# A graph-transformer layer in one kernel: normalised rows kept in memory by the gate pass, the last base added by GpSimd there, and a new opening and last pass

## The chip, the cores and the metric

One core of a Trainium2 chip runs the whole layer as one program. The metric is the device time of an execution in microseconds (us), the median of several runs. The core has five engines with a stream of instructions each, and each works its stream in order: TensorE (PE, with PEld for its weight loads), VectorE (DVE), ScalarE (ACT), GpSimd (POOL) and SyncE (SP, which here only issues transfers). They wait for one another by semaphores that the program sets by hand.

## The reference

x is 6250 rows of 512 numbers, and there are 100000 edges, sorted by their target row. The layer is

```python
xn = layernorm(x)
x = x + segment_sum(edge_weight * xn[src], dst) @ Wg + bg      # graph part
      + mix(xn)                                                  # linear attention, 8 heads
x = x + ffn(layernorm(x))

# mix: q = elu(xn Wq + bq) + 1, k = elu(xn Wk + bk) + 1, v = xn Wv + bv
#      out = (q (k^T v)) / (q . sum of k) per head, then out @ Wp + bp
# ffn of z:
gh = relu(z @ gfc1_w.T + gfc1_b)
g = mean over rows of (gh @ gfc2_w.T + gfc2_b)                   # 8 gate values
W1m, b1m, W2m, b2m = W + sum over experts of g[e] * tv_W[e]      # merged weights
res = z + relu(z @ W1m.T + b1m) @ W2m.T + b2m
ffn = (res - mean(res)) * rsqrt(var(res) + 1e-5) * lng + lnb
```

The gate values are a mean over all rows, so the merged weights exist only when a pass over all of z is over.

## The kernel before

The rows are 49 tiles of 128. `acc`, which stays in SBUF, holds x and collects all that is added to it. Almost every product is done with split operands: a number is a high and a low 16-bit part, and three products of parts (high.high, high.low, low.high) make one of full width. So a value that enters a product costs ScalarE an instruction for the high part and VectorE one for the low part, ending in `...h` and `...l` or in index 0 and 1 of a tile. The scale of each weight is a power of two from the largest absolute value in it: VectorE reduces (`mx`), GpSimd takes the maximum over partitions (`mxa`), and a chain of small VectorE instructions (`powers`) makes the scale. Weights come in as f32 and are split by the same two engines.

The stages, in order:

- **Opening.** SyncE loads three weights (Wg, Wk, Wq) into `stage`, the biases, four tiles of x, the edge lists, and more of x. ScalarE and VectorE make the split weights.
- **Head pass.** One tick per tile: ScalarE writes the normalised rows twice, `xnb` (f32) and the high part in `xhl`; VectorE the low part; TensorE transposes both parts (`xtb`) and multiplies by Wg; ScalarE and VectorE split the result (`yb`). SyncE stores three tiles of 256 KB per tick, to `x_rows` (rows), `xt_rows` (transposed) and `y_rows` (product). The first ticks also hold VectorE's work on the edge lists (`edge_integers` and after).
- **Edge phase.** The program is written out slot by slot. In each slot GpSimd gathers rows of `y_rows` for a group of edges by four indirect transfers, TensorE multiplies them with `hots` (edge weights by position; the result is `part`) and places the sums with `plc`, and VectorE adds them to `acc`. From slot `K_FIRST` every 11 slots take six k tiles: TensorE makes k from `xta` (reloaded), ScalarE and VectorE its feature (`mb`, `kf`) and split it (`kh`, `kl`), and one or two slots later `m_product` adds the product of the tile's rows `xr` (reloaded from `x_rows`) and k. From slot `TURN` (89) follow seven slots that make the attention's matrix from Wv and Wp, and then the q tiles, one in two slots.
- **Tail opening and gate pass.** The gate weights G are made; then one tick per tile: statistics of `acc` (VectorE), `zn` and `zh` (ScalarE), `zl` (VectorE), transposes (`ztg`, stored to `zt_rows`), and the gate product, whose rectified sum over rows is taken by ScalarE (`gjunk`).
- **Weight merge.** Gate values, then tv_W1 on VectorE and tv_W2 (`tvW2`, 4 MB, loaded here) on TensorE.
- **Last pass.** Per quad of four tiles TensorE makes the hidden values from `xd` (reloaded `zt_rows`), ScalarE and VectorE split them (`hT`); per tile TensorE makes the product with W2m; ScalarE makes z again from `acc` (`zq`), VectorE `res` and its statistics; after a quad's statistics ScalarE normalises (`zr`), VectorE multiplies by the gains `lngb`, and GpSimd adds `acc`, to which it had added the bases `lnbb`. SyncE stores `ob`.

The loops of the passes are one function per engine and pass (`head_tick`, `tail_tick`, `out_tick`), called by `row_ticks`; `back(g, j, n)` is the tile n ticks ago. `at_least` waits for a semaphore with a computed value.

## Time and profile before

| | us |
|---|---|
| three runs | 1868.76, 1864.04, 1862.97 |
| their median | 1864.04 |
| the profiled execution, its own time | 1869.05 |
| its span, first to last instruction | 1867.1 |
| TensorE busy in the span | 1551.2 (83%) |
| VectorE busy | 1212.3 (65%) |
| ScalarE busy | 702.6 (38%) |
| GpSimd busy | 920.1 (49%) |

The mean granted clock of TensorE is 0.929 of 2.4 GHz. By the trace the stages lie about so: opening to 97 us, head pass to 238, edge phase with k tiles from 247 to 797, the turn to 830, q tiles to 1434, tail opening to 1461, gate pass to 1621, weight merge to 1663, last pass to the end. A share of the whole span is a mean over these; what bounds one of them is read from its own windows. GpSimd's transfers are issued by its own instructions and count as busy for the time of issuing.

### The profile page before, as it was taken

Reading aid. Unit: us, or ns where it says so; the run is one execution under the profiler, and the core shown is the slowest. Engines: PE = TensorE matmul, PEld = TensorE weight load, DVE = VectorE, ACT = ScalarE, POOL = GpSimd, SP = SyncE. Lnnn points to the kernel's source line nnn. Section 1 sums busy time; section 2 is a strip of 40 time slices with the busy share of each in tenths; the row PEclk is TensorE's granted clock in tenths of the full one; section 3 lists DMA queues with packets and bytes.
Section 4 is the critical chain, followed back from the end, with each engine's and each line's share of the span. In section 5 each row is a group of like instructions: output and inputs, shape, how many; then the busy total and the mean of one; then the engine's idle time right before and its main releaser. Section 6 shows DMA issues by size and latency. Waiting matters only on the chain.

```text
span 1867.1 us, 27602 instructions
## 1 busy us (share of the span) xinstructions
PE 1551.2 (83%) x8551; PEld 673.3 (36%) x8551; DVE 1212.3 (65%) x2230; ACT 702.6 (38%) x1098; POOL 920.1 (49%) x919
## 2 busy tenths in 40 slices
PE   0689969889889888788888888888887899888883
PEld 0345423333333333333333333333333444453331
DVE  7888734555554555446677666677667666458996
ACT  2266522232222322213333333333333577425554
POOL 3000056666666666746666666666663000016776
PEclk9899989999999999978999999999998899989997
DMA  5389777777777777746666666666674322323342
GB/s 181 130 297 323 275 240 227 224 234 224 233 228 226 230 227 230 209 120 199 199 198 197 199 196 197 198 200 196 196 216 140 142 79 79 127 99 108 135 138 81
DMA packets 149271, 353.64 MB, mean 189 GB/s; under 512 B 24773, under 2 KB 30551, under 8 KB 149155
## 3 DMA queue, kind: packets, MB, share of 16 engines
q0 software_dynamic: 62720, 205.57, 37.4%
q1 hardware_dynamic: 84926, 145.42, 23.0%
q8 instruction: 60, 0.98, 0.2%
q10 hardware_dynamic: 1509, 1.21, 0.2%
q14 instruction: 56, 0.46, 0.1%
HBM read 287.93 MB, written 65.38 MB: 189 GB/s over the span
## 4 chain that ended last, share of the span: by engine, by line
PE 47%; DVE 17%; issue 11%; another core or an unknown queue 11%; ACT 9%; DMA 3%; DVEq 1%; ACTq 0%; SPq 0%; POOL 0%; POOLq 0%
PE bank L1550 29%; PE bank L1633 6%; PE bank L1659 6%; PE bank L1649 4%; ACT mb L642 2%; ACT part L636 1%; DVE st L1058 1%; PE bank L1592 1%; DVE res L1511 1%; ACT qT L663 1%; DVE zr L1539 1%; DVE acc L1164 1%; DVE zl L1092 1%; DVE qk L1211 1%
## 5 line engine op out<-in xcount | busy, mean ns | idle before, releaser
L850 POOL DMA_INDIRECT rows<-y_rows,idxT x784 | 768.2, 980 | 598.4 <-issue 394.4
L1164 DVE SCALAR_TENSOR_TENSOR acc<-bank,maskt,acc 128x512 f32 x392 | 275.4, 744 | 164.6 <-remote 73.6
L642 ACT ACTIVATE mb<-bank,ones,ncols 128x512 f32<-128x512 f32 x98 | 76.3, 779 | 523.0 <-remote 309.4
L1659 PE MATMUL bank<-part,plc 128*128 128x512 f32 x392 | 215.2, 631 | 25.5 <-issue 14.1
L1550 PE MATMUL bank<-KVP,qT 128*128 128x512 f16 x588 | 167.2, 445 | 67.9 <-ACT qT L663 59.9
L1649 PE MATMUL bank<-rows,hots 128*32 128x512 f16 x2352 | 190.0, 404 | 25.1 <-issue 18.0
L636 ACT COPY part<-bank 128x512 f32<-128x512 f32 x196 | 112.9, 577 | 193.3 <-remote 112.4
L1550 PE MATMUL bank<-Wg,xtb 128*128 128x512 f16 x588 | 142.9, 396 | 25.0 <-DVE xtb L1103 24.8
L1550 PE MATMUL bank<-Wk,xta 128*128 128x512 f16 x588 | 146.9, 403 | 0.3 <-issue 0.3
L1550 PE MATMUL bank<-Wq,xta 128*128 128x512 f16 x588 | 136.5, 382 | 0.0
L1550 PE MATMUL bank<-ztg,G 128*128 128x512 f16 (+1 forms) x624 | 135.8, 370 | 0.0
L1633 PE MATMUL bank<-xr,kh 128*128 128x512 f16 x392 | 123.9, 399 | 13.2 <-DVE kl L1191 7.1
L1649 PEld LDWEIGHTS bank<-rows,hots 128*32 128x32 f16 x2352 | 76.0, 144 | 146.9 <-issue 128.8
L1550 PEld LDWEIGHTS bank<-KVP,qT 128*128 128x128 f16 x588 | 61.0, 111 | 169.3 <-ACT qT L663 76.3
L1205 DVE SCALAR_TENSOR_TENSOR kf<-bank,cols,mb 128x512 f32<-128x512 f32 x49 | 36.8, 751 | 122.0 <-ACT mb L645 86.0
L1184 DVE SCALAR_TENSOR_TENSOR kf<-bank,cols,mb 128x512 f32<-128x512 f32 x49 | 36.6, 747 | 119.2 <-ACT mb L645 98.9
...
L1659 PEld LDWEIGHTS bank<-part,plc 128*128 128x128 f32 x392 | 68.9, 195 | 82.7 <-issue 54.1
L891 POOL TENSOR_TENSOR ob<-zr,acc 128x512 f32<-128x512 f32 x49 | 63.1, 1289 | 54.8 <-DVE zr L1539 52.7
L1550 PEld LDWEIGHTS bank<-Wg,xtb 128*128 128x128 f16 x588 | 56.6, 101 | 91.9 <-DVE xtb L1103 19.0
L1550 PEld LDWEIGHTS bank<-Wk,xta 128*128 128x128 f16 x588 | 56.1, 102 | 78.9 <-issue 27.5
L1550 PE MATMUL bank<-xd,W1m 128*128 128x512 f16 (+1 forms) x312 | 71.4, 382 | 10.9 <-DMA xd<-zt_rows 7.2
...
## 6 DMA issues: line engine op xcount, KB each, us to landing
...
```

The source lines that it names most:

```text
L636: nc.scalar.copy(part32[:, s % 2, :], edge_bank(s)[:, :]).then_inc(part_kept, 1)
L642: nc.scalar.activation(mb[:, :], of[:, :], ACT.Relu, scale=ncols[:, col:col + 1], bias=ones[:, 0:1]).then_inc(f_min, 1)
L663: nc.scalar.copy(qT[:, t % 2], turned16(1)).then_inc(q_out, 1)
L850: pool.indirect_dma_start(out=rows[:, slot].rearrange("p a d -> p (a d)"), out_offset=None, in_=y_rows, in_offset=bass.IndirectOffsetOnAxi ...
L891: pool.tensor_tensor(ob[:, b, :], zr[:, b, :], flat(acc, t), ALU.add).then_inc(ob_made, 1)
L1164: nc.vector.scalar_tensor_tensor(out=flat(acc, tile + m), in0=placed_bank(s)[:, :], scalar=maskt[:, m, s:s + 1], in1=flat(acc, tile + m), ...
L1184: nc.vector.scalar_tensor_tensor(out=kf[:, b, :], in0=bank[5][:, :], scalar=cols[:, 1:2], in1=mb[:, :], op0=ALU.mult, op1=ALU.max).then_in ...
L1205: nc.vector.scalar_tensor_tensor(out=kf[:, 0, :], in0=q_bank(t)[:, :], scalar=cols[:, 2:3], in1=mb[:, :], op0=ALU.mult, op1=ALU.max).then_ ...
L1550: ins = nc.tensor.matmul(dest, lhs, rhs, start=(n == 0 and only), stop=(n == len(pairs) - 1), skip_group_check=not only)
L1633: ins = nc.tensor.matmul(bank[c][:, :], (kh, kl)[p][:, b, s], xr[:, b, q, :], start=isinstance(t, int) and t == 0 and i == 0, stop=isinsta ...
L1649: ins = nc.tensor.matmul(edge_bank(s)[W * i:W * i + W, :], hots[:, k, p, :, m + i], rows[:, K4 * (s % RING) + i, q, :], start=n == 0, stop ...
L1659: nc.tensor.matmul(placed_bank(s)[:, :], plc[:, s // WG % 3, s % WG, :], part32[:, s % 2, :], start=True, stop=True).then_inc(placed, 1)
```

## The change

- **Opening.** ScalarE's queue loads Wg alone; x tiles 0 to 3 come first on SyncE's queue, then the edge lists, x 4 to 7, the biases. Only Wg's scale is made ahead; its parts in tick 0. Wk and Wq are loaded by SyncE in tick `KQ_AT` (40) and reduced, scaled and split in ticks 42 to 48. GpSimd splits both of their biases. The seven transfers that pack the edge lists move from ScalarE's start to SyncE's tick 41. Wv is loaded after the head pass, Wp after the last k tile.
- **Rows.** `x_rows` is gone. In the edge phase SyncE loads x itself (`xraw`), ScalarE normalises it again (`x_again`, twice: f32 and high part), VectorE makes the low part (`x_lower`); `m_product` waits for that.
- **Gate.** gfc1_w is loaded early in the q tiles, its reduction and scale move to slots `TURN + 18` to `TURN + 28`.
- **Gate pass.** SyncE stores `zn` to `z_rows` (f32); ScalarE's `zn` of a tile waits for the store two tiles earlier. GpSimd adds `lnbb` to `acc` as soon as ScalarE has read the tile. Two of the eight experts of tv_W2 are loaded ahead of the pass, the rest behind it, and TensorE merges them pair by pair.
- **Last pass.** `zq` is loaded from `z_rows`. VectorE's `res` also gives the row's sum, VectorE makes the negative mean (`negm`), ScalarE squares the deviations with a sum (`dev2`), and five ticks later VectorE makes `cen` = (res - mean) * gains and `ob` = cen * rsr + acc. ScalarE's `zq` and `zr`, VectorE's statistics and GpSimd's part are gone.

```diff
@@ sync: opening, head, edge phase
-            for k, w in enumerate((gnn_w, Wk, Wq)):
-                sp.dma_start(stage[:, k], w.rearrange("(c p) n -> p c n", p=P)).then_inc(w_loaded[k], 16)
...
             for j in range(Q4):
                 load_x(0, j)
             load_edges()
             for j in range(Q4):
                 load_x(1, j)
+            load_biases()
...
-                    sp.dma_start(row_tile(x_rows, t), xhl[:, j % 4].rearrange("p a d -> p (a d)")
-                                 ).then_inc(x_kept[j % 4], 16)
+                if isinstance(g, int) and tile_at(g, j) == KQ_AT:
+                    for k, (dest, w) in enumerate(((Wkraw, Wk), (Wqraw, Wq))):
+                        sp.dma_start(dest[:, :, :], w.rearrange("(c p) n -> p c n", p=P)).then_inc(w_loaded[k + 1], 16)
+                if isinstance(g, int) and tile_at(g, j) == KQ_AT + 1:
+                    pack_edges()
...
-                at_least(sp, m_done, t - 1)
-                sp.dma_start(xr[:, b].rearrange("p a d -> p (a d)"), row_tile(x_rows, t)).then_inc(xr_in[b], 16)
+                at_least(sp, xr_high, 2 * (t - 1))
+                    sp.dma_start(xraw[:, b], row_tile(x[0:(T - 1) * P, :], t)).then_inc(xr_in[b], 16)
@@ scalar: edge phase
+            def x_again(t):
+                act.wait_ge(xr_in[b], 16 * (t // 2) + 16)
+                at_least(act, xr_low, t - 1)
+                at_least(act, m_done, t - 1)
+                for to in (xn32[:, b, :], xr[:, b, 0, :]):
+                    nc.scalar.activation(to, xraw[:, b, :], ACT.Identity, scale=rs[:, t:t + 1], bias=nb[:, t:t + 1]
+                                         ).then_inc(xr_high, 1)
...
-                for slot_of, after, work in ((k_slot, 1, k_feature), (q_slot, 1, q_feature), (k_slot, 2, k_higher),
+                for slot_of, after, work in ((k_slot, 1, k_feature), (k_slot, 1, x_again), (q_slot, 1, q_feature),
+                                             (k_slot, 2, k_higher), (q_slot, 2, q_higher)):
@@ vector: head, edge phase
+                if at == KQ_AT + 2:
+                    link(weight_largest(1, Wkraw))
+                if at == KQ_AT + 3:
+                    link(weight_largest(2, Wqraw))
+                if at == KQ_AT + 4:
+                    kq_scale()
+                if at == KQ_AT + 7:
+                    weight_low(1, Wk16, Wkraw, low_made)
+                if at == KQ_AT + 8:
+                    weight_low(2, Wq16, Wqraw, wq_low)
...
+                nc.vector.tensor_tensor(xr[:, b, 1, :], xn32[:, b, :], xr[:, b, 0, :], ALU.subtract).then_inc(xr_low, 1)
@@ gate pass: scalar, sync, gpsimd
+                if loop is tail:
+                    at_least(act, z_kept[b], 16 * half_at(g, j))
...
+            load_tv2(0)
+                    sp.dma_start(row_tile(z_rows, t), zn[:, b, :]).then_inc(z_kept[b], 16)
...
+                    pool.wait_ge(tail.high, 2 * t + 2)
+                    pool.tensor_tensor(flat(acc, t), flat(acc, t), lnbb[:, :], ALU.add).then_inc(based, 1)
@@ vector: weight merge
-            dve.wait_ge(gate_done, 3)
-            link(nc.vector.tensor_copy(b2f[:, :], bank[7][0:1, :]))
-            split(nc.vector, None, b2f, b216, None, link).then_inc(bias_split, 1)
             dve.wait_ge(w1_done, 1)
...
+            dve.wait_ge(gate_done, 3)
+            link(nc.vector.tensor_copy(b2f[:, :], bank[7][0:1, :]))
+            split(nc.vector, None, b2f, b216, None, link).then_inc(bias_split, 1)
@@ last pass: vector, scalar
-                                                   in1=zq[:, b, :], op0=ALU.mult, op1=ALU.add).then_inc(res_made, 1)
-                    nc.vector.bn_stats(st6[:, j % Q4, :], res[:, j, :]).then_inc(six_made, 1)
+                                                   in1=zq[:, b, :], op0=ALU.mult, op1=ALU.add,
+                                                   accum_out=rsum[:, j // Q4, j % Q4:j % Q4 + 1]).then_inc(res_made, 1)
...
+                    nc.vector.scalar_tensor_tensor(out=cen[:, :], in0=res[:, j5, :], scalar=negm[:, par5, i5:i5 + 1],
+                                                   in1=lngb[:, :], op0=ALU.add, op1=ALU.mult).then_inc(gained, 1)
...
+                    nc.vector.scalar_tensor_tensor(out=ob[:, b5, :], in0=cen[:, :], scalar=rsr[:, par5, i5:i5 + 1],
+                                                   in1=flat(acc, t5), op0=ALU.mult, op1=ALU.add).then_inc(ob_made, 1)
...
-                nc.vector.tensor_tensor(zr[:, b, :], zr[:, b, :], lngb[:, :], ALU.mult).then_inc(gained, 1)
+                    nc.scalar.activation(squares[:, :], res[:, j1, :], ACT.Square, bias=negm[:, par, i:i + 1],
+                                         accum_out=dev2[:, par, i:i + 1]).then_inc(squared, 1)
```

The instructions of ScalarE in the edge phase, where two k tiles fall into neighbouring slots, before: `mb` is the feature of a k tile (two instructions), `kh` the high part, `part` the copy of an edge group.

```order
L636 COPY part_146<-bank 128x512 [waits placed,partial_done]
L642 ACTIVATE mb<-bank,ones,ncols 128x512 [waits f_used,f_done]
L645 ACTIVATE mb<-mb 128x512 [waits f_min]
L636 COPY part_146<-bank 128x512 [waits placed,partial_done]
L642 ACTIVATE mb<-bank,ones,ncols 128x512 [waits f_used,f_done]
L645 ACTIVATE mb<-mb 128x512 [waits f_min]
L653 ACTIVATE kh<-kf,sc 128x512 [waits m_done,f_used]
L636 COPY part_146<-bank 128x512 [waits placed,partial_done]
L653 ACTIVATE kh<-kf,sc 128x512 [waits m_done,f_used]
```

The same place now.

```order
L687 COPY part_153<-bank 128x512 [waits placed,partial_done]
L693 ACTIVATE mb<-bank,ones,ncols 128x512 [waits f_used,f_done]
L696 ACTIVATE mb<-mb 128x512 [waits f_min]
L708 ACTIVATE xn_127<-xraw,nb,rs 128x512 [waits m_done,xr_low,xr_in0]
L708 ACTIVATE xr<-xraw,nb,rs 128x512
L687 COPY part_153<-bank 128x512 [waits placed,partial_done]
L693 ACTIVATE mb<-bank,ones,ncols 128x512 [waits f_used,f_done]
L696 ACTIVATE mb<-mb 128x512 [waits f_min]
L708 ACTIVATE xn_127<-xraw,nb,rs 128x512 [waits m_done,xr_low,xr_in1]
L708 ACTIVATE xr<-xraw,nb,rs 128x512
L714 ACTIVATE kh<-kf,sc 128x512 [waits m_done,f_used]
L687 COPY part_153<-bank 128x512 [waits placed,partial_done]
```

Between the two `mb` of the second tile and the `kh` of the first stand two more instructions, the second tile's rows.

SyncE's transfers at the start of the gate pass, before: the experts' tv_W1, and then the stores of the transposed tiles.

```order
L517 DMA tvW_156<-in_L_ffn_tv_W 128x2x512 [waits maxes_made,graw_turned]
L517 DMA tvW_156<-in_L_ffn_tv_W 128x2x512 x7
L525 DMA zt_rows<-ztg 128x1024 [waits tail_turned_out] x2
L525 DMA zt_rows<-ztg 128x1024 [waits tail_turned_kept0,tail_turned_out]
L525 DMA zt_rows<-ztg 128x1024 [waits tail_turned_kept1,tail_turned_out]
```

And now, with the first pair of tv_W2 and the stores of the normalised rows.

```order
L548 DMA tvW_163<-in_L_ffn_tv_W 128x2x512 [waits maxes_made,graw_turned]
L548 DMA tvW_163<-in_L_ffn_tv_W 128x2x512 x7
L552 DMA tvW_171<-in_L_ffn_tv_W 128x4x256 x2
L563 DMA z_rows<-zn 128x512 [waits tail_high] x2
L569 DMA zt_rows<-ztg 128x1024 [waits tail_turned_out]
L563 DMA z_rows<-zn 128x512 [waits tail_high,z_kept0]
L569 DMA zt_rows<-ztg 128x1024 [waits tail_turned_out]
L563 DMA z_rows<-zn 128x512 [waits tail_high,z_kept1]
```

Two loads and the first two stores of `zn` stand now between the experts and the first transposed tile, and from then on the two kinds of stores take turns.

VectorE in the last pass, two tiles of a quad before.

```order
L1497 ISA
L1498 SCALAR_TENSOR_TENSOR hT<-h_166,sc,hT 128x512 [waits h_out]
L1539 TENSOR_TENSOR zr<-zr,lngb 128x512 [waits zr_made]
L1508 REGISTER_ALU
L69 REGISTER_ALU [waits o_done,zq_made]
L1511 SCALAR_TENSOR_TENSOR res<-bank,cols,zq 128x512 [waits zr_made]
L1516 BN_STATS st_59<-res 128x6 [waits two_made,res_made]
L1497 REGISTER_ALU
L1498 SCALAR_TENSOR_TENSOR hT<-h_166,sc,hT 128x512 [waits h_out]
L1539 TENSOR_TENSOR zr<-zr,lngb 128x512 [waits zr_made]
```

And now.

```order
L1597 REGISTER_ALU [waits z_in1]
L1599 SCALAR_TENSOR_TENSOR res,rsum<-bank,cols,zq 128x512 [waits o_done]
L1610 SCALAR_TENSOR_TENSOR cen<-res,negm,lngb 128x512 [waits ob_made]
L1614 TENSOR_SCALAR negm<-rsum 128x1 [waits res_made]
L1617 REGISTER_ALU
L72 ISA [waits based,r_scale,gained]
L1622 ISA [waits out_kept0]
L1622 SCALAR_TENSOR_TENSOR ob<-cen,rsr,acc 128x512
L1595 ISA
L1597 REGISTER_ALU [waits z_in0]
```

The statistics and the product with `lngb` have gone, and `cen`, `negm` and `ob` have come in.

## Rows read from the trace of the kernel before

**Rows 1.** Windows: stretch, length, busy us (instructions) per engine, granted clock, DMA share, GB/s

```profile
core 0: us, PE busy (x) PEld busy (x) DVE busy (x) ACT busy (x) POOL busy (x), PEclk, DMA share, GB/s
100.00:200.00 100.00, 97.20 (x624) 50.66 (x623) 83.87 (x176) 67.11 (x101) 0.00 (x0) 1.00 0.92 323
300.00:780.00 480.00, 427.32 (x2253) 164.69 (x2253) 253.29 (x461) 137.51 (x215) 319.92 (x328) 0.96 0.75 227
1461.00:1621.00 160.00, 152.47 (x979) 76.88 (x976) 90.45 (x204) 106.27 (x195) 0.00 (x0) 0.99 0.20 74
1700.00:1840.00 140.00, 114.43 (x475) 43.30 (x475) 128.24 (x185) 83.94 (x125) 100.86 (x74) 0.95 0.38 131
```

**Rows 2.** Timeline of VectorE in the opening: start, length, instruction, idle before and releaser

```profile
15.60 2.29 DVE L938 TENSOR_REDUCE mx<-stage 128x1 f32<-128x2048 f32 x1 [2.37 <-DMA stage<-in_L_mix_Wq]
...
19.16 0.15 DVE L945 TENSOR_SCALAR mxa<-mxa 128x1 f32<-128x1 f32 x1 [0.57 <-POOL mxa L817]
...
39.48 1.29 DVE L1058 BATCH_NORM_STATS2 st<-acc 128x6 f32<-128x512 f32 x2
...
41.80 2.34 DVE L1110 SCALAR_TENSOR_TENSOR Wq<-stage,sc,Wq 128x2048 f16<-128x2048 f32 x1
```

**Rows 3.** Timeline of SyncE's queue in the opening

```profile
14.73 11.16 SPq L432 DMA_DIRECT2D srow<-in_dst  x1
25.94 3.11 SPq L437 DMA_DIRECT2D acc<-in_x  x5
```

**Rows 4.** Timeline between the head pass and the edge phase

```profile
238.24 0.58 SPq L474 DMA_DIRECT2D Wp<-in_L_mix_Wp  x1
...
247.49 0.58 PE L1550 MATMUL bank<-krows,ones 3*128 3x512 bf16 x1 [11.65 <-DMA xta<-xt_rows]
```

**Rows 5.** Timeline of the edge phase where two k tiles are neighbours

```profile
518.47 0.71 ACT L653 ACTIVATE kh<-kf,sc 128x512 f16<-128x512 f32 x1
...
520.01 0.98 PE L1633 MATMUL bank<-xr,kh 128*128 128x512 f16 x2 [2.13 <-DVE kl L1191]
```

**Rows 6.** Waits of TensorE, 262 to 797: us in total, times, longest

```profile
PE bank L1633 <- DVE kl L1191: 7.1, 4, 2.1
```

**Rows 7.** Timelines of the tail opening: SyncE's queue, ScalarE, TensorE

```profile
1440.49 6.88 SPq L517 DMA_DIRECT2D tvW<-in_L_ffn_tv_W  x8
...
1446.30 0.83 ACT L598 ACTIVATE zn<-acc,nb,rs 128x512 f32<-128x512 f32 x1
...
1461.47 4.80 PE L1550 MATMUL bank<-ztg,G 128*128 128x512 f16 x12
```

**Rows 8.** The tile zt_rows, 1440 to 1490: its stores from issue to landing

```profile
DMA to landing us min/median/max: 2.0/2.0/10.1
```

**Rows 9.** Timeline of GpSimd in the last pass: one addition

```profile
1753.73 1.27 POOL L891 TENSOR_TENSOR ob<-zr,acc 128x512 f32<-128x512 f32 x1 [0.78 <-DVE zr L1539]
```

**Rows 10.** Waits of TensorE in the gate pass, 1461 to 1621

```profile
PE bank L1592 <- DVE zl L1092: 7.2, 19, 0.7
```

**Rows 11.** Timeline of VectorE at the start of the gate pass

```profile
1468.67 0.69 DVE L1092 TENSOR_TENSOR zl<-zn,zh 128x512 f16<-128x512 f32 x1 [3.18 <-ACT zh L598]
```

**Rows 12.** VectorE's lines, 1700 to 1840: count, busy us, mean ns, idle before

```profile
L1539 DVE TENSOR_TENSOR zr<-zr,lngb 128x512 f32<-128x512 f32 x38 | 52.8, 1389 | 9.9 <-ACT zr L774 9.5
L1511 DVE SCALAR_TENSOR_TENSOR res<-bank,cols,zq 128x512 f32<-128x512 f32 x37 | 27.4, 740 | 0.0
...
L1498 DVE SCALAR_TENSOR_TENSOR hT<-h,sc,hT 128x512 f16<-128x512 f32 x18 | 13.8, 769 | 0.0
L1522 DVE SCALAR_TENSOR_TENSOR nbr<-var,rsr 128x4 f32<-128x4 f32 x9 | 10.7, 1187 | 0.3
```

**Rows 13.** Timelines of the weight merge: TensorE, then VectorE

```profile
1635.62 0.79 PE L1550 MATMUL bank<-ident,W2raw 128*128 128x128 f32 x2 [4.41 <-DMA tvW<-in_L_ffn_tv_W]
...
1641.89 0.41 DVE L403 CAST b<-b2f 1x512 bf16<-1x512 f32 x1
...
1650.73 1.66 DVE L1469 SCALAR_TENSOR_TENSOR W1m<-bank,sc,W1m 128x256 f16<-128x256 f32 x4 [0.98 <-ACT W1m L734]
...
1654.87 1.42 DVE L1478 TENSOR_REDUCE mx<-bank 128x1 f32<-128x512 f32 x2 [1.97 <-PE bank L1550]
```

403 lines of the change are left out of this document (228 added, 175 removed).

## The prediction

> **What bounds the kernel now.** I read the busy time of each engine by stage first, because no engine bounds the whole program. The head pass is TensorE's, 97.2 of 100 us, with the DMA engines close behind at a share of 0.92. In the edge phase TensorE works 427 of 480 us while GpSimd spends 320 us on issuing gathers, and ScalarE and VectorE are 29% and 53% busy. The gate pass is TensorE's too: 152.5 of 160 us, at a granted clock of 0.99 (the 2.4 GHz level), and GpSimd does nothing there. The last pass belongs to VectorE: 128.2 of 140 us, against 114.4 of TensorE and 100.9 of GpSimd [rows 1]. Then I read the seams in the timeline, where nothing is full: opening, head to edges, edges to gate, weight merge. The change takes work out of the last pass and puts other work into stages that TensorE bounds, so what counts there is whether it stays beside TensorE; the waits of TensorE tell that.
>
> **Opening.** Before, the head's first tick on VectorE (statistics of tiles 4 and 5) starts at 39.48, after three weight reductions, two weight lows and a bias split [rows 2]. Now only Wg stands ahead, and that tick waits for x tile 4. Its load stands behind the edge loads on SyncE's queue, whose last one kept the queue for 11.16 us, so that x went at 25.94 [rows 3]. If the queue takes as long again, less some 3.5 us of weight and bias issues that leave its head, tile 4 is there at about 24; if the 11.16 us were a wait for the bytes ahead (2 MB less now), at about 17.5. I take 22.5: **-17** (-16 to -22). The edge integers behind it on VectorE keep their place in its order and move with it.
>
> **Head pass.** One of four 256 KB transfers per tile goes, the store of the rows. TensorE's idle time there is 2.8 us in 100, 3.7 over the 133 us of steady tiles. The share of 0.92 says that the lanes were full, not that TensorE waited for them: **-4** (0 to -8, if its operations themselves are held up by as much).
>
> **Head's end.** Wk and Wq now come in from tick 40. VectorE gets two reductions of 2.29, two lows of 2.34, and the scale's 14 linked small operations at 0.15 and a gap of 0.05, with 0.57 for a round through GpSimd [rows 2]: 9.3 + 2.8 + 0.6 = 12.7 us. ScalarE gets two highs, some 2.3 each at VectorE's price. VectorE has 16 idle us in about 32 tiles there [rows 1], 0.5 a tile, so 4 in the last eight ticks hide some of it. The 2 MB ahead of the x^T and y stores cost 2 to 3 us once: 12.7 - 4 + 2.3 = **+11** (+5 to +18). GpSimd, which does nothing in the head pass [rows 1], splits both biases meanwhile; if it ends after the last y, that is up to 3 us, which I price at nothing, as the eight ticks left are 24 us or more.
>
> **Head to edges.** TensorE's first matmul of the edge phase waits 11.65 us for an x^T load that stands behind 2 MB of weights: it starts 247.49 - 238.24 = 9.25 us after the second weight's issue [rows 4]. One MB now goes ahead; the other is loaded at the end of the k tiles, and the products that need it come two to three slots later, which is some 15 us. Half of 9.25: **-4.5** (-2 to -6).
>
> **Edge phase.** Each of 49 k tiles gets two activations on ScalarE (0.71, the price of the high part [rows 5]) and a subtraction of about 0.7 on VectorE, for which the product M waits. At 29% and 53% busy that fits, with one exception. About every 64 us two k tiles fall into neighbouring slots; there the chain of exp and high on ScalarE and low on VectorE is what TensorE waits for: high at 518.47, product at 520.01 after 2.13 idle us [rows 5]. In the new order two activations stand between exp and the high part, and the subtraction behind the low: 2 x 0.71 + 0.7 = 2.1 us at each of eight such places, 17 in all. Only four waits are put down to that low, 7.1 us together [rows 6], so some of the eight have room: **+12** (0 to +25). In the Q phase the gate's reduction and scale add **+2** (0 to +3).
>
> **Edges to gate.** The gate's reduction and scale are gone from here, about 3 us. But zn has two buffers now, and the third normalise (1446.30 before) waits until the first zn's store has landed. That store stands on the queue behind eight expert loads (from 1440.49, 6.88 us) and two more [rows 7]; the first store after the eight took 10.1 us to land where the median takes 2.0 [rows 8]. With 5 MB ahead in place of 4 I expect 1440.5 + 6.9 + 10.1 + 2.6 = 1460, so tiles 2 and 3 come 14 us later on ScalarE. The gate matmuls started at 1461.47 [rows 7], behind the rest of this opening, which hides about half: **+6.5** (0 to +11).
>
> **Gate pass.** GpSimd, idle here, adds the base: 49 additions of 1.27 [rows 9]. But TensorE already waits 7.2 us in 19 places for VectorE's zl [rows 10], a subtraction of two SBUF operands that the same ScalarE instruction releases. In the last pass VectorE's product of two SBUF operands took 1.39 in the mean beside those additions [rows 12], where zl takes 0.69 [rows 11]: they keep each other out. A lost race costs up to 1.27 us a tile. VectorE sat idle before zl, 3.18 us in that row, and so is ready; I let it win mostly: **+7** (0 to +20). The extra 256 KB store per tile I take at nothing, as the DMA share is 0.20 [rows 1]; without that room it would cost as much as the head's store.
> The Trainium skill has this as a rule (page "SBUF — State Buffer", section "Who interferes with whom"): VectorE and GpSimd share a pair of ports as an exclusive lock, a VectorE instruction with two SBUF inputs contends with a GpSimd one that reads SBUF, and the order of issue says who blocks. The stretched product agrees with it. By it alone, whoever starts first in the gate pass, the sum would be +7 or rival (b).
>
> **Weight merge.** W2's matmuls start at 1635.62, after 4.41 idle us, when the last of 4 MB has landed; in pairs they can start some 4 us earlier. But the split of b2, six operations of 3.5 us that ended at 1642.3, moves behind W1's low part, which ended at 1652.4, and so in front of W2's reduction at 1654.87: it can start at 1655.9 [rows 13]. **+1** (-3 to +2).
>
> **Last pass.** 37 tiles in 140 us are 15.1 us a quad. VectorE's rows are, per tile, res 0.74, the product 1.39, the hidden low 0.38, and per quad 1.19 for nbr [rows 12], beside statistics. New per tile: res 0.74 and 0.1 for its sum, centring 0.7 and output 0.7 (by zl [rows 11]), the mean 0.15 [rows 2], the low 0.38: 2.8, with 0.1 to 0.3 of waits on itself and a reciprocal 2.9 to 3.1, so 11.6 to 12.4 a quad. Nothing stretches, as GpSimd no longer takes part. TensorE's own floor is 114.4 / 140 x 15.1 = 12.3 [rows 1]. With a z load ahead of each res I take 12.8 (12.3 to 14.2): 11 quads at -2.3 are -25, and the drain, without GpSimd's last addition, gives -1: **-26** (-10 to -32). ScalarE loses two activations a tile and gains one.
>
> **Sum.** -17 - 4 + 11 - 4.5 + 12 + 2 + 6.5 + 7 + 1 - 26 = -12. The profiled execution took 1869.05 us (its span 1867.1), 5.0 above the median of 1864.04. 1869 - 12 = 1857 on its scale, **1852** on the median's.
>
> **Rivals.**
> (a) The inserted work hides: the k pairs have room and the head's ticks swallow the weights, so that +12, +11 and +7 become +5, +2 and +2, and the last pass runs at TensorE's 12.3 (-32): 1852 - 21 - 6 = 1825. For it: idle ScalarE and VectorE [rows 1]. Against: waits that are there already [rows 6, 10].
> (b) Slower: GpSimd's addition takes the port before zl. In three tiles of four, 37 x 1.27 = 47 us come in place of 7: 1892. It decides from some 18 us more, 20 lost races. For it: both start from one release. Against: VectorE idles before zl, ready.
> (c) The last pass stays VectorE's at some 14 us a quad, because the sum and the waits on itself cost more than rows of before show: -12 in place of -26, 1866, no change.
> (d) The edge phase loses at every pair and a few times more (+25), and the head's end is +18: 1852 + 20 = 1872, slower.
>
> **How the numbers follow.** Forecast 0.45, (a) 0.20, (b) 0.10, (c) 0.13, (d) 0.12. About 0.3%, 5.6 us, is what a measurement of this kernel can tell from no change: 1858.4 to 1869.6. The forecast's own spread is 1842 to 1862, four fifths of it faster: 0.36 + 0.20 + 0.03 of (c) = 0.59. The rest of the forecast and of (c) are 0.19, the same; (b) and (d) 0.22, slower. The range leaves out a third of (a) at its lower end and (b): 1827 to 1882.
>
> **What would show it.** The head's first tick on VectorE near 22; the last y only some 10 us earlier; M waiting 2 us more at neighbouring k tiles; the third zn waiting for a store; zl stretched in few gate tiles; 12.8 us a quad at the end, with VectorE and TensorE both above 90%. I am wrong if zl is stretched in most tiles, if M's waits stay at 7 us, or if the quads stay above 14.

## The result: slower by 1.2%, and the profile after

The changed kernel took 1888.03 us in the median of ten runs (1879.57 to 1905.03), the kernel before beside it 1867.63 (ten runs, 1862.97 to 1873.36): a ratio of 1.0118, interval 1.0088 to 1.0148. 1852 was predicted, faster; it is slower. The profiled execution took 1897.95 us, 10 above its median; before's 1869.05. So the two traces differ by 28.9 us where the medians differ by 20.4.

Both traces were cut at the same marks (first product with Wg in the head, VectorE's low part `yb` of tiles 0, 38 and 48 as the y of a tile, first k product, first q product, and so on). The 10 us between the first y product and tile 0's y (9.9 and 10.5) are in no row, so the differences add up to 28.3. In us:

| from mark to mark | before | after | difference | predicted |
|---|---|---|---|---|
| start to first y product | 47.3 | 33.6 | -13.7 | -17 |
| y of tile 0 to tile 38 | 147.8 | 147.6 | -0.2 | -4 |
| tile 38 to last y | 31.6 | 47.3 | +15.7 | +11 |
| last y to first k product | 10.9 | 7.9 | -3.0 | -4.5 |
| first k to first q product | 583.1 | 608.5 | +25.3 | +12 |
| first q product to last edge addition | 604.1 | 610.2 | +6.0 | +2 |
| last edge addition to first gate product | 26.7 | 39.3 | +12.6 | +6.5 |
| first gate product to last `gjunk` | 160.8 | 166.0 | +5.2 | +7 |
| last `gjunk` over first W2 product to first `res` | 47.5 | 50.0 | +2.5 | +1 |
| first `res` to last output issue | 190.4 | 168.3 | -22.1 | -26 |

The four windows of the kernel after that answer to [rows 1], with the stretches moved to its own stages:

```profile
100.00:200.00 100.00, 91.68 (x592) 47.64 (x589) 78.91 (x169) 62.62 (x95) 0.00 (x0) 0.98 0.76 252
300.00:780.00 480.00, 416.74 (x2143) 159.91 (x2143) 264.97 (x478) 186.30 (x290) 317.26 (x312) 0.92 0.71 217
1505.00:1665.00 160.00, 146.93 (x915) 72.59 (x914) 95.11 (x203) 103.54 (x188) 78.73 (x49) 0.99 0.39 145
1740.00:1860.00 120.00, 109.39 (x461) 41.53 (x460) 89.06 (x204) 56.20 (x115) 0.00 (x0) 0.99 0.71 228
```

TensorE lost work in the first three (97.2 to 91.7 of 100 us, 427 to 417 of 480, 152 to 147 of 160) and bounds the fourth now, at 109.4 of 120, where VectorE did. The first window reaches past tile 38 into the head's end, so its loss is that of the seam; the steady tiles alone come with the first experiment. The edge phase also shows a lower granted clock: 0.92 after 0.96. The seams follow in order of time.

**Opening.** GpSimd's queue after (start, length, instruction, idle time before it):

```profile
12.94 0.13 POOL L853 IOTA stepi<- 128x1 int32 x1 [10.53 <-issue]
...
23.67 0.38 POOL L871 PARTITION_ALL_REDUCE mxa<-mx  x1 [7.25 <-issue]
```

VectorE's queue after:

```profile
10.60 2.25 DVE L993 TENSOR_REDUCE mx<-Wgraw 128x1 f32<-128x2048 f32 x1
...
24.08 0.15 DVE L1004 TENSOR_SCALAR mxa<-mxa 128x1 f32<-128x1 f32 x1 [6.66 <-POOL mxa L871]
...
25.90 1.28 DVE L1117 BATCH_NORM_STATS2 st<-acc 128x6 f32<-128x512 f32 x2
```

SyncE's queue after, which answers to [rows 3]: x tile 4 goes at 16.01, ten us earlier.

```profile
8.15 7.81 SPq L439 DMA_DIRECT2D srow<-in_dst  x1
16.01 1.82 SPq L444 DMA_DIRECT2D acc<-in_x  x4
```

The first tick's statistics stand at 25.90 (39.48 in [rows 2]), but not because of x, whose tile 5 had landed by 19.5. Wg's reduction is done at 12.85, and its maximum over partitions comes at 23.67: GpSimd sat 10.53 us before its first iota and 7.25 before the all-reduce, with nothing in the profile to wait for. Before, the same iota had no such gap:

```profile
2.67 0.13 POOL L799 IOTA stepi<- 128x1 int32 x1 [0.30 <-issue]
```

**Head's end.** VectorE after, at tile 39:

```profile
200.57 0.69 DVE L1160 COPY xtb<-bank 128x1024 f16<-128x1024 f16 x1 [8.14 <-DMA xt_rows<-xtb]
```

VectorE may write this transposed tile only when an earlier one has been stored, and that store stands behind the 2 MB of Wk and Wq. The first k product then waits 8.68 us where [rows 4] had 11.65.

**Edge phase.** One pair of neighbouring k tiles after, ScalarE, VectorE and TensorE; compare [rows 5]:

```profile
464.60 0.80 ACT L708 ACTIVATE xn<-xraw,nb,rs 128x512 f32<-128x512 f32 x1
...
465.31 0.80 ACT L708 ACTIVATE xr<-xraw,nb,rs 128x512 f16<-128x512 f32 x1
466.01 0.71 ACT L714 ACTIVATE kh<-kf,sc 128x512 f16<-128x512 f32 x1
...
466.76 0.75 DVE L1262 SCALAR_TENSOR_TENSOR kl<-kf,sc,kh 128x512 f16<-128x512 f32 x1 [4.23 <-ACT kh L714]
...
467.43 0.69 DVE L1269 TENSOR_TENSOR xr<-xn,xr 128x512 f16<-128x512 f32 x1
...
468.27 1.01 PE L1719 MATMUL bank<-xr,kh 128*128 128x512 f16 x2 [4.53 <-DVE xr L1269]
```

The product M waits for the whole chain: two activations that make x's row again, then the high part of k, then its low part, then the low part of x. Its waits in the k phase, which answer to [rows 6] (us in total, times, longest):

```profile
PE bank L1719 <- DVE xr L1269: 24.8, 9, 4.9
...
PE bank L1719 <- issue: 10.6, 6, 6.3
```

**Edges to gate.** SyncE's queue, ScalarE and TensorE after; compare [rows 7]:

```profile
1471.32 6.95 SPq L548 DMA_DIRECT2D tvW<-in_L_ffn_tv_W  x8
...
1478.31 4.04 SPq L552 DMA_DIRECT2D tvW<-in_L_ffn_tv_W  x2
...
1482.46 2.92 SPq L563 DMA_DIRECT2D z_rows<-zn  x2
...
1491.97 0.81 ACT L648 ACTIVATE zn<-acc,nb,rs 128x512 f32<-128x512 f32 x1 [15.76 <-DMA z_rows<-zn]
...
1504.87 3.94 PE L1636 MATMUL bank<-ztg,G 128*128 128x512 f16 x12
```

The third `zn` waits 15.76 us for the first one's store, issued behind ten loads. The longest landing of such a store took 9.4 us, where the median of the pass takes 2.0; [rows 8] had 10.1.

**Gate pass.** Lines of VectorE and GpSimd after, 1510 to 1660 (busy us, mean ns, idle before):

```profile
L943 POOL TENSOR_TENSOR acc<-acc,lnbb 128x512 f32 x32 | 52.5, 1642 | 55.9 <-ACT zh L648 55.9
...
L1149 DVE TENSOR_TENSOR zl<-zn,zh 128x512 f16<-128x512 f32 x42 | 30.9, 735 | 44.3 <-ACT zh L648 43.8
```

GpSimd's addition is the stretched one, 1.64 us where [rows 9] had 1.27; `zl` went from 0.69 ([rows 11]) to 0.735 in the mean, as three of 43 are stretched (1.0 to 1.7 us) and the median stays at 0.69. VectorE's `rs`, a small instruction once per quad, went from 0.17 to 0.44:

```profile
L1135 DVE TENSOR_SCALAR rs<-rs x8 | 3.5, 440 | 0.3
```

ScalarE's `zn` waits for the `nb` behind it, and TensorE for `zl` (us in total, times, longest; ScalarE 1510 to 1660, TensorE the whole pass):

```profile
ACT zn L648 <- DVE nb L1137: 6.8, 10, 2.3
...
PE bank L1678 <- DVE zl L1149: 12.6, 19, 2.0
```

Before, `zn` waited for no `nb`, and TensorE's waits for `zl` were 7.2 us in 19 places [rows 10]: the 5.4 us more are the whole loss of this pass.

**Last pass.** Lines of VectorE after, 1740 to 1860, for [rows 12]:

```profile
L1599 DVE SCALAR_TENSOR_TENSOR res<-bank,cols,zq 128x512 f32<-128x512 f32 x36 | 26.9, 748 | 16.8 <-PE bank L1636 16.7
L1622 DVE SCALAR_TENSOR_TENSOR ob<-cen,rsr,acc 128x512 f32<-128x512 f32 x35 | 26.3, 752 | 14.1 <-DMA out<-ob 7.4 <-DVE cen L1610 6.6
L1610 DVE SCALAR_TENSOR_TENSOR cen<-res,negm,lngb 128x512 f32<-128x512 f32 x35 | 26.0, 742 | 0.0
```

TensorE's waits there:

```profile
PE bank L1636 <- DMA xd<-zt_rows: 9.7, 7, 2.3
```

A quad takes 13.2 us in the mean (15.0 before), from the fifth `res` to the last. From one quad's first product with W2m to the next quad's it is 12.1 to 12.7 where nothing disturbs, and 13.5 to 16.1 in five quads, where the load of `xd` lands late: 3.0, 6.7 and 7.9 us at least, in the median and at most, against 2.8, 5.4 and 5.8 before.

### The profile page after: what moved, and what is told of

It reads as the page before. It is cut to its first block and busy times, and to the rows that moved or that the text cites. A ratio compares the mean times of both kernels' runs of the same rounds, so it can differ in the third digit from the quotient of the medians.

```text
span 1896.1 us, 28077 instructions
## 1 busy us (share of the span) xinstructions
PE 1566.9 (83%) x8551; PEld 677.6 (36%) x8551; DVE 1201.9 (63%) x2317; ACT 733.5 (39%) x1195; POOL 892.1 (47%) x885
## 3 DMA queue, kind: packets, MB, share of 16 engines
q1 hardware_dynamic: 92735, 158.38, 25.2%
## 5 line engine op out<-in xcount | busy, mean ns | idle before, releaser
L914 POOL DMA_INDIRECT rows<-y_rows,idxT x784 | 786.0, 1003 | 421.5 <-issue 221.8
L1719 PE MATMUL bank<-xr,kh 128*128 128x512 f16 x392 | 130.1, 416 | 35.5 <-DVE xr L1269 24.8
L943 POOL TENSOR_TENSOR acc<-acc,lnbb 128x512 f32 (+1 forms) x49 | 78.7, 1612 | 122.8 <-ACT zh L648 70.6
L1636 PEld LDWEIGHTS bank<-Wg,xtb 128*128 128x128 f16 x588 | 56.7, 102 | 107.5 <-DVE xtb L1160 33.6
L1719 PE MATMUL bank<-xr,kl 128*128 128x512 f16 x196 | 81.2, 414 | 0.0
```

The source lines that it names most:

```text
L914: pool.indirect_dma_start(out=rows[:, slot].rearrange("p a d -> p (a d)"), out_offset=None, in_=y_rows, in_offset=bass.IndirectOffsetOnAxi ...
L943: pool.tensor_tensor(flat(acc, t), flat(acc, t), lnbb[:, :], ALU.add).then_inc(based, 1)
L1636: ins = nc.tensor.matmul(dest, lhs, rhs, start=(n == 0 and only), stop=(n == len(pairs) - 1), skip_group_check=not only)
L1719: ins = nc.tensor.matmul(bank[c][:, :], (kh, kl)[p][:, b, s], xr[:, b, q, :], start=isinstance(t, int) and t == 0 and i == 0, stop=isinsta ...
```

## The experiments

Each is the changed kernel with the edit shown. "before" is the kernel before, run beside it on the same chip; the change's own ratio is 1.0118 [1.0088, 1.0148].

**Rows stored again (e1).** The head stores `x_rows`, the edge phase loads `xr`; `x_again` and `x_lower` go.

```diff
+                    sp.dma_start(row_tile(x_rows, t), xhl[:, j % 4].rearrange("p a d -> p (a d)")
+                                 ).then_inc(x_kept[j % 4], 16)
...
-                    sp.dma_start(xraw[:, b], row_tile(x[0:(T - 1) * P, :], t)).then_inc(xr_in[b], 16)
+                sp.dma_start(xr[:, b].rearrange("p a d -> p (a d)"), row_tile(x_rows, t)).then_inc(xr_in[b], 16)
...
-((k_slot, 1, k_feature), (k_slot, 1, x_again), (q_slot, 1, q_feature),
+((k_slot, 1, k_feature), (q_slot, 1, q_feature),
```

> The kernel after, with one part undone: the head pass stores the normalised rows again, and the edge phase loads them (no second normalising on ScalarE, no subtraction on VectorE). Theory (the rows' second making holds the product M where two k tiles are neighbours, and each stall also sets the gathers back): the stretch from the first k product to the turn falls from 576 us to 551 to 555, M's waits of 2.4 us and more fall from eight to the two or three of before, and the head pass gets at most 4 us longer; some 20 us in all, 1868. Rival (the edge phase got longer because its gathers start 6.7 us later and because of the new neighbours in its queues): the stretch stays at 565 or more.

Measured 1879.30 (ten runs), ratio 1.0035 [1.0010, 1.0060]: 0.8% or 15.5 us back, where the theory had some 20. From the first k product to the turn (the first product with Wv) it took 553.6 us, where the theory had 551 to 555 and the change took 576.5, and one wait of M over 2.4 us is left of eight. From the first k to the first q product it took 590.0 us. The windows of this stretch, which end 0.3 us ahead of the mark in the table, at the matmul of q's bias, split the difference in four kernels. Before:

```profile
247.49:830.32 582.83, 514.59 (x2653) 202.42 (x2653) 296.36 (x541) 159.59 (x249) 374.98 (x384) 0.93 0.72 218
```

After:

```profile
246.93:855.06 608.13, 523.25 (x2652) 204.72 (x2653) 325.00 (x590) 224.38 (x347) 395.23 (x389) 0.91 0.69 211
```

Rows stored:

```profile
250.47:840.44 589.97, 521.77 (x2653) 204.34 (x2653) 297.48 (x545) 160.02 (x250) 381.00 (x391) 0.93 0.71 219
```

Rows made again at the slot's end, which is the next experiment:

```profile
247.62:834.77 587.15, 512.26 (x2652) 201.50 (x2653) 325.32 (x590) 224.27 (x347) 388.19 (x389) 0.93 0.71 219
```

Length less TensorE's busy time is its idle time: 68.2 before, 84.9 after, 68.2 with the rows stored. So making the rows again costs TensorE 16.7 us of waiting in these traces. The other 8.7 us are the same matmuls taking longer, at a granted clock of 0.91 in place of 0.93: TensorE was at its 1.2 GHz level for 113 of the 608 us after, and for 78 of the 583 before. All runs of this study together, by this stretch, with TensorE's waits before the product M (first to last tile, all releasers) beside its idle time:

| rows of x | idle us | mean | waits before M, us | mean |
|---|---|---|---|---|
| stored: before, e1, e9, e11, e12 | 68.2, 68.2, 64.2, 67.3, 70.4 | 67.7 | 13.5, 10.4, 15.6, 15.3, 16.3 | 14.2 |
| made again at a slot's end: e2, e8 | 74.9, 74.2 | 74.5 | 27.2, 21.6 | 24.4 |
| made again as in the change: after, e3 to e7, e10 | 84.9, 76.4, 75.6, 80.8, 78.9, 88.0, 84.5 | 81.3 | 35.4, 34.5, 31.6, 34.7, 31.2, 38.3, 34.7 | 34.3 |

The waits before M keep the three kinds apart without overlap. Idle time is a weaker measure, as it is not free of the clock: in the last row TensorE's busy time went from 508.9 us (e7, clock 0.94) to 530.6 (e4, clock 0.89) for the same work, and e7 has the most idle time, e4 the least.

Nor is the clock only that of one execution. In this stretch it is 0.912 in the mean of the seven as in the change, six of them at 0.92 or less, and 0.933 of the five with the rows stored, all at 0.93 or 0.94; over whole executions it is 0.921 in the change's twelve and 0.929 in 58 of the kernel before. The mean busy times of the two kinds differ by 4.1 us (521.7 and 517.6). The mean clock is not all of it, as at 0.93 the busy time was 512.3 us in e2 and 521.8 in e1. What lowers the clock no run here separates.

The same run tells what the store costs in the head. Its window of the steady tiles:

```profile
97.00:185.00 88.00, 85.54 (x552) 44.44 (x550) 74.71 (x157) 59.80 (x91) 0.00 (x0) 1.00 0.94 324
```

And the kernel after, without the store:

```profile
97.00:185.00 88.00, 85.55 (x554) 44.56 (x553) 74.70 (x159) 58.84 (x90) 0.00 (x0) 1.00 0.73 245
```

The DMA share falls from 0.94 to 0.73, and TensorE is as busy as before: taking the store away gave the steady head nothing.

**Rows made again, later in the slot (e2).** Only ScalarE's order changes.

```diff
-((k_slot, 1, k_feature), (k_slot, 1, x_again), (q_slot, 1, q_feature),
+((k_slot, 1, k_feature), (q_slot, 1, q_feature),
...
                 keep_part(s)
+                t = tile_of(k_slot, s - 1)
+                if t is not None:
+                    x_again(t)
```

> The kernel after, with ScalarE's two activations that make the rows again moved behind the copy of the edge group at the end of the same slot; nothing else is changed, so the number of instructions stays. Theory (their place ahead of the first tile's high part is what delays M): the stretch from the first k product to the turn falls from 576 us to 558 to 565, as only VectorE's subtraction behind the low part is left on the chain. Rival (their number, not their place, or VectorE's subtraction): 572 or more.

Measured 1885.96 (five runs), ratio 1.0087 [1.0058, 1.0117]; its interval overlaps the change's, so the times alone decide nothing. The profiled run is its fastest (1875.36). To the turn it took 562.4 us, which is in the theory's range, but e3 and e6, with the order of the change, took 563.7. The waits before M decide: 27.2 us here and 21.6 in e8, with the same order, so half of the 20 us that the rows cost there goes. What is left here waits for the low part of x (13.7 us in eight places) and for that of k (8.6 in three).

**Expert loads spread (e3).** One of the eight loads per tick, the first pair of tv_W2 late in the pass.

```diff
-            for e in range(NE):
+            def load_tv1(e):
                 sp.dma_start(tvW1[:, e], ...).then_inc(tv1_loaded, 16)
...
-            load_tv2(0)
...
                     sp.dma_start(row_tile(z_rows, t), zn[:, b, :]).then_inc(z_kept[b], 16)
+                if isinstance(g, int) and 0 <= tile_at(g, j) < U:
+                    load_tv1(j)
+                if isinstance(g, int) and tile_at(g, j) == T - 9:
+                    load_tv2(0)
```

> The kernel after, with the eight expert loads of tv_W1 issued one in each of the first eight ticks of the gate pass, behind that tick's store of zn, and the first pair of tv_W2 issued nine ticks before its end. Theory (the first zn store stands behind 5 MB on SyncE's queue, and the third normalise waits for it): the third normalise no longer waits 15.8 us; last edge addition to first gate product falls from 39.3 us to 24 to 28. Rival (other work of this opening is as late): 33 or more. In the gate pass itself nothing or up to 3 us more, if stores then wait behind single loads.

Measured 1874.53 (ten runs), ratio 1.0037 [1.0010, 1.0064]. From the last edge addition to the first gate product it took 27.8 us, in place of 39.3 (before 26.7), and the third `zn` starts with no wait:

```profile
1465.01 0.81 ACT L650 ACTIVATE zn<-acc,nb,rs 128x512 f32<-128x512 f32 x1
```

So the wait is that of a store behind 5 MB of loads, shown.

**Edge lists packed early (e4)** and **Wk and Wq apart (e6).** The first moves the seven packing transfers from tick 41 to tick 3. The second does this too and loads Wq in four parts in ticks 40 and 41, and Wk in tick 7.

```diff
-                if isinstance(g, int) and tile_at(g, j) == KQ_AT + 1:
+                if isinstance(g, int) and tile_at(g, j) == 3:
                     pack_edges()
...   (e6 alone, without its waits for semaphores)
-                    for k, (dest, w) in enumerate(((Wkraw, Wk), (Wqraw, Wq))):
-                        sp.dma_start(dest[:, :, :], w.rearrange("(c p) n -> p c n", p=P)).then_inc(w_loaded[k + 1], 16)
+                if isinstance(g, int) and tile_at(g, j) in (KQ_AT, KQ_AT + 1):
+                    for c in range(2 * (tile_at(g, j) - KQ_AT), 2 * (tile_at(g, j) - KQ_AT) + 2):
+                        sp.dma_start(Wqraw[:, c], Wq.rearrange("(c p) n -> p c n", p=P)[:, c]).then_inc(w_loaded[2], 16)
+                if isinstance(g, int) and tile_at(g, j) == U - 1:
+                    sp.dma_start(Wkraw[:, :, :], Wk.rearrange("(c p) n -> p c n", p=P)).then_inc(w_loaded[1], 16)
```

> The kernel after, with the seven transfers that pack the edge lists moved from tick 41 to tick 3 of the head pass on SyncE's queue. Theory (they keep SyncE for 9.3 us just when the x^T store is due, which stalls VectorE 8.1 us): tile 39's y falls from 12.4 us behind tile 38's to about 6, the last y from 239.0 to 231 to 234. Rival (the 2 MB of Wk and Wq ahead of the store are the stall): tile 39 stays 10 us or more behind, and the last y at 237 or more. In tick 3 itself VectorE's edge work covers the 9.3 us.

> The kernel after, with Wk loaded at the end of tick 7 of the head pass, Wq in four parts in ticks 40 and 41, and the packing of the edge lists in tick 3. Moving the packing alone left tile 39's y 12.5 us behind tile 38's. Theory (what stalls tile 39 is the 2 MB of Wk and Wq ahead of the x^T store on the queue): tile 39 comes 4 to 7 us behind tile 38, the last y at 240 - 6 = 234 or so, with 1 to 3 us lost at tick 7. Rival (the reductions of VectorE and the small operations are the loss whatever the loads do): the last y at 238 or later.

e4 measured 1885.68 (five runs), 1.0082 [1.0056, 1.0108], again not apart from the change; VectorE still waits 8.1 us at tile 39. The rival holds: the packing is not the cause. e6, 1881.01 in one run, has the wait at the same place, but shorter:

```profile
197.38 0.69 DVE L1162 COPY xtb<-bank 128x1024 f16<-128x1024 f16 x1 [3.24 <-DMA xt_rows<-xtb]
```

Its last y comes at 235.5 (239.0 in the change), near the theory's 234. The 2 MB ahead of the store were the cause of that wait. The other part of the seam is VectorE's work on the two weights, which no edit took away: from tile 38's y to the last VectorE is busy for 31.9 us in the change, 31.5 in e6 and 19.1 before.

**Queues that wait (e5).** SyncE's and ScalarE's first loads wait until GpSimd's first iota is done.

```diff
+            sp.wait_ge(pool_set, 13)
             for j in range(Q4):
                 load_x(0, j)
...
+            act.wait_ge(pool_set, 13)
             act.dma_start(Wgraw[:, :, :], ...
```

> The kernel after, with SyncE's and ScalarE's first loads held back until GpSimd has finished its first iota. In the kernel after that iota started at 12.94 us instead of 2.67, after 10.5 us in which GpSimd waited for nothing that the profile shows, and the maximum over partitions for Wg's scale came at 23.67, 10.8 us after VectorE had reduced Wg. Theory (GpSimd's code comes in over the same DMA engines, and the loads issued first fill them): the iota at about 2.7, the loads 2 to 3 us later, the first y product at 33.6 - 7 = 26 or so. Rival (GpSimd is late for another reason): the iota after 10 us again and the first y product at 33 or later.

One run, 1903.92. With no load under way the iota still starts late, after 7.32 us in place of 10.53, and the first y product comes at 35.8: the rival holds, and traffic can be the cause of some 3 us at most:

```profile
9.72 0.13 POOL L855 IOTA stepi<- 128x1 int32 x1 [7.32 <-issue]
```

**GpSimd ends with an iota (e10).** The theory left was code: in the program before, GpSimd's last instructions were additions, in the change they are all-reduces, and each execution starts with what the one ahead of it left.

```diff
             pool.partition_all_reduce(mxa[:, 2:4], mx[:, 2:4], P, RMAX).then_inc(maxes_all, 1)
+            pool.iota(stepi[:, :], pattern=[[P, 1]], base=0, channel_multiplier=1).then_inc(pool_set, 1)
```

> The kernel after, with one more iota of GpSimd at the very end of its program, behind the last maximum over partitions, where GpSimd is idle. With an iota as the last work the first iota starts at 2.7 us as before, Wg's scale comes at 14 to 18 instead of 24, and the first y product at 26 to 30 instead of 33.6. Rival (it is not what the execution before left, but the program itself or its place): the first iota at 9 to 13 again and the first y product at 33 or later.

One run, 1885.60, with the first y at 26.3 (33.6 in the change). GpSimd's queue:

```profile
2.70 0.12 POOL L853 IOTA stepi<- 128x1 int32 x1 [0.29 <-issue]
...
15.97 0.38 POOL L871 PARTITION_ALL_REDUCE mxa<-mx  x1 [9.81 <-issue]
...
1703.09 0.13 POOL L950 IOTA stepi<- 128x1 int32 x1 [7.58 <-issue]
```

An instruction added at 1703 us, where nobody waits for it, takes 7.58 us of idle time there, and the same iota at the start of the next execution has its 10.5 us back. That what one execution leaves behind decides the start of the next is shown (e11 and e12 end so too, and their first iota waits 0.29 us); that it is code is argued, as no row shows a load of it. The all-reduce still pays its own 9.81.
The Trainium skill (page "GPSIMD Engine Reference", section "Instruction dispatch") says that library code is loaded at run time and that the first call after that costs some 6 us, with no instruction for it in the profile. The gaps put down to "issue" here, 9.81 and 7.58 us, and those in the change's opening, 10.53 and 7.25, agree in kind and are longer.

**Merge in the old order (e7).** W1's transposes go ahead of the third of W2's four pairs, in place of ahead of the last, and b2's split back ahead of W1.

```diff
-                if i == len(TV2_PAIRS) - 1:
+                if i == 2:
...
+            dve.wait_ge(gate_done, 3)
+            link(nc.vector.tensor_copy(b2f[:, :], bank[7][0:1, :]))
+            split(nc.vector, None, b2f, b216, None, link).then_inc(bias_split, 1)
...   (the same three lines go from behind W1's low part)
```

> The kernel after, with two things of the weight merge put back: W1's transposes stand in the middle of W2's products instead of ahead of the last pair, and the split of b2 stands ahead of W1's reduction again. In the kernel after, the first W2 product to the first res took 41.1 us against 34.2 before. Theory (W1's chain starts 5 us later, and the split of b2 stands in front of W2's reduction): 41.1 falls to 34 to 36. Rival (the loads of z and the first hidden products set that stretch): 39 or more.

One run, 1875.86. From the first W2 product to the first `res`: 33.4 us (41.1 in the change, 34.2 before). TensorE and VectorE in the change:

```profile
1679.70 3.78 PE L1931 MATMUL bank<-ident,W2raw 128*128 128x128 f32 x16
...
1694.70 1.04 PE L1938 MATMUL bank<-ident,W1raw 128*128 128x128 f32 x8
...
1705.02 1.42 DVE L1564 TENSOR_REDUCE mx<-bank 128x1 f32<-128x512 f32 x2
```

In e7:

```profile
1675.58 1.04 PE L1939 MATMUL bank<-ident,W1raw 128*128 128x128 f32 x8
...
1683.86 1.42 DVE L1565 TENSOR_REDUCE mx<-bank 128x1 f32<-128x512 f32 x2 [1.45 <-PE bank L1946]
```

W1's transposes stood 15.0 us behind the start of W2 in the change, 10.1 before and 10.4 in e7; all of W1's chain, and behind it W2's reduction, followed. The two parts of the edit were not run apart.

**All mends together (e8, e9, e11).** e8 has the edits of e2, e3, e6 and e7, with one clearing of a constant on GpSimd moved behind its iotas. e9 has those of e1, e3, e6 and e7, e11 those of e9 and e10.

> The kernel after with five repairs together: the rows' second making at the end of its slot, expert loads one per tick, Wk and Wq loaded apart with the packing early, the weight merge's order put back, and GpSimd's one new memset moved behind its iotas, which gives its program the same first instructions as before. By the stage marks of the single runs: -5 to -16 for the edge phase, -11, -4, -7, so 1888 - 27 to 1888 - 38: 1850 to 1861, against 1868 before: faster by 0.4 to 1%. For the memset: if the place of the iota in GpSimd's program is what held it for 7 to 10 us, the iota is at 2.7 again and another 4 to 8 us come off the opening (1845 to 1855); if not, it is at 9 to 13 and the first y product at 33 or later.

> The same without the memset's move, and with the rows stored in the head pass and loaded again in the edge phase, as before, instead of made again. Marks of the single runs: -16 from the rows (measured), -11, -4, -7: 1850, 0.9% faster than before. Theory (the rows' second making has no place in the edge phase): as fast as or faster than the run with it moved. Rival (the head's fourth transfer costs as much as the edge phase gains once the making is moved): 5 us or more slower than that run.

> The same added to the version with the rows stored and three stages repaired (1846 us, 0.9885 of before). Theory: another 4 to 8 us off, 1838 to 1842, 0.985 of before. Rival: no change from 1846.

| | us | runs | against before |
|---|---|---|---|
| e8, rows made again | 1857.11 | 10 | 0.9927 [0.9900, 0.9955] |
| e9, rows stored | 1845.89 | 6 | 0.9885 [0.9845, 0.9924] |
| e11, rows stored, iota at the end | 1838.21 | 6 | 0.9821 [0.9792, 0.9850] |

e8 lies in the forecast of 1850 to 1861. e8 and e9 ran on one chip and differ in the rows and the clearing: 11 us between the medians, so the theory of e9 holds, and in the profiled executions TensorE idles 74.2 and 64.2 us between k and q. e8's iota still starts at 12.75 after 10.37 us, so the clearing ahead of it is not the cause. e11 falls where its theory had it; its interval touches that of e9, but its first y product comes at 26.7 where e9 has 34.1. e11 beats both kernels, the one before by 1.8%; against the change 0.9821 / 1.0118 = 0.971, an estimate over two chips.

**xd ahead of z (e12).** e11, with the loads of `xd` issued before those of `zq`.

```diff
+                if j % Q4 == 0 and not (isinstance(q, int) and q + 2 >= NQ):
+                    sp.wait_ge(h_done, FC * (q + 1))
+                    load_zd(q + 2, j // Q4, 1 if isinstance(q, int) and q + 2 == NQ - 1 else Q4)
```

(the same three lines go from their old place, a few lines on)

> The version of 1838 us (rows stored, four stages repaired) with one order changed on SyncE's queue in the last pass: the 1 MB load of the next but one quad's transposed tiles goes ahead of the z load of the same tick, so that it no longer waits for that tile's res. In the kernel after, TensorE waited 9.7 us in seven places for these loads (6.7 us from issue to landing, in the median) and the quads took 12.6 to 16 us where an undisturbed one takes 12.6. Theory (the load is issued 1.3 us too late and stands behind the z load): waits of 2 us or less in all, every quad but a few at 12.5 to 12.8, 3 to 8 us off the last pass, 1830 to 1835. Rival (the bytes set it, as the DMA share is 0.7 in this pass): the waits move to z and res, and the time stays at 1838.

1854.05 on a chip where the kernel before took 1886.29: 0.9861 [0.9825, 0.9898], not apart from e11. The waits for `xd` are gone, but others came:

```profile
PE bank L1634 <- DVE hT L1583: 12.5, 10, 2.0
```

No quad takes 16 us now (two did in e11), but the eight in the middle take 13.0 to 13.6, where e11's others take 12.5 to 12.8. The pass took 164.1 us from the first `res` to the last output issue, 167.9 in e11. So the waits moved, as the rival said, though to `hT`, and the late `xd` was not the whole of what the last pass missed; what else holds it stays open.

## Why the prediction was wrong

The sum was -12 and the traces show +28.9: 41 us. They do not come from one step: of the ten rows of the table nine missed to the same side. Of the rivals (b) did not happen, and (a) and (c) neither. (d) comes nearest, with +25 in the edge phase and +18 at the head's end; but a third of the first is longer matmuls, which it did not mean, and it left the other steps as they were. Two steps had the path wrong, the opening and the gate pass; one charged a gain to something that was no wait, the head pass; the edge phase and the seams were mis-sized or counted on an overlap that did not come; and no step had a term for the clock. What the runs say of each:

- **Opening** (-17, came to -13.7). The step took x tile 4 for the bound, at 22.5, and x was there by 19.5. What bound was the all-reduce for Wg's scale on GpSimd, to which the step gave no price; the one round through GpSimd in its rows took 0.57 us [rows 2], without such a gap. e10 gives 7.2 us back.
- **Head pass** (-4, came to -0.2). The step failed: it charged all of TensorE's idle time over the steady tiles, 3.7 us, to the full lanes, without a wait that named them. e1 and the change have the same busy time at DMA shares of 0.94 and 0.73.
- **Head's end** (+11, came to +15.7). Mis-sized was the price of the 2 MB ahead of the stores, put at 2 to 3 us: they cost VectorE 8.1, and half of them 3.2 (e6). VectorE's work was right, 12.8 us more busy time (31.9 for 19.1) where 12.7 was worked out, and 5.1 of it took the place of idle time, where 4 was expected: 12.8 - 5.1 + 8.1 = 15.8.
- **Head to edges** (-4.5, came to -3.0). Half of the 9.25 us was expected to go, and 3 went: the wait is 8.68 where it was 11.65. No run was made for this step.
- **Edge phase** (+12, came to +25.3). The chain is the one that was named, at the places that were named: 16.7 us of idle time in this trace, 13.6 between the means of the runs (81.3 and 67.7). Mis-sized was the cost of a place: M's waits grew from 13.5 to 35.4 us, 2.7 in the mean for each of the eight places where 2.1 was the price in full, so on the whole the places had none of the room that brought 17 down to 12. The other 8.7 us are longer matmuls, in this trace with a lower clock, for which the sum had no term. Between the means of the runs this is 4.1 us, so a part is that execution and a part came with the change in most of them.
- **Q phase** (+2, came to +6.0). The traces put it down to the matmuls and not to the gate's reduction and scale holding TensorE: its idle time in this phase is 81.2 us after and 80.8 before, its busy time 529.3 and 523.7. The first 169 us show a clock of 0.89 where before shows 0.92. All thirteen changed kernels take 606.8 to 613.3 us here, with the matmul of the first bias, where before took 604.4; no experiment was made for it, so the cause is open.
- **Edges to gate** (+6.5, came to +12.6). The wait was the one named, and nearly of the size: the third `zn` stands 26.4 us behind the last edge addition, where 1460 meant 25.2 (11.5 before). What failed was the overlap. Of the 14.9 us of delay half was to be hidden by what stands ahead of the gate matmuls, and 2.3 were: they start 12.9 us behind the third `zn`, 15.2 before. e3, which takes the wait away, brings the stretch to 27.8.
- **Gate pass** (+7, came to +5.2). VectorE wins mostly, as was said, and the addition is stretched, from 1.27 to 1.64 us. The Trainium skill's rule (page "SBUF — State Buffer", section "Who interferes with whom") is that the two engines lock each other out of a shared pair of ports; the trace agrees, and the engine that mostly loses here is GpSimd. But the sum's path was lost races of `zl`, and only three of 43 are stretched. By the trace most of the 5.4 us come through the small `rs` once per quad, as ScalarE's next `zn` waits for it: the first of TensorE's waits in a quad grew by 0.4 us. That the size came out near is in part luck, and no run took the addition away.
- **Merge** (+1, came to +2.5). The gain ahead of W2 came, 4.4 us. Overlooked was that W1's transposes also moved, from the middle of W2's products to ahead of the last pair, 5 us later; b2's split, which was seen, is by that the smaller part of the 6.9 us lost behind (41.1 for 34.2). e7 gives 7.7 back with both undone.
- **Last pass** (-26, came to -22.1). The mechanism was right: no stretched product, VectorE no longer the bound. Not both engines are above 90%, as was said: TensorE is at 91%, VectorE at 74%. The quads lost to late loads are the miss; in e9 no quad takes over 12.8 us and the pass 157.8. It has the same code here: in the eleven others with this code the pass took 165.4 to 174.7 us, so -22.1 is one draw among -16 to -33.

Without the 8.7 us of longer matmuls in the edge phase, 32 are left: 4 to 6 each at the head's end, the edge phase, the q phase, edges to gate and the last pass, 1.5 to 4 each in the opening, the head, the seam to the edges and the merge, less 2 at the gate pass. Five of the ten terms lie outside their own bounds, all on the dear side: the opening, the edge phase (by 0.3), the q phase, edges to gate and the merge. The upper bounds of the terms add up to +51, but the range ended at 1882, 18 above the kernel before, as if misses would cancel. The change's own parts are not of one kind: the last pass (-22) and the opening (-14) are gains that stay, the rows made again a loss (15.5 us in e1) that bought nothing in the head, and the losses between the edges and the gate and in the merge are of order alone, since e3 and e7 take nearly all of them away without touching the work. At the head's end e6 takes 5.3 of the 15.7 away; the rest is VectorE's work in a new place.
